# Indirect DMAs in groups of two, each group held in POOL's sequencer by a no-op, without drains

**Profiler page.** One profiled execution on the slowest core, in us unless ns is written; L12 is line 12 of the kernel. 1 busy time (PEld: TensorE's weight loads), 2 busy tenths in 40 slices (PEclk: granted clock), 3 DMA queues, 4 the chain that ended last, 5 costly groups with the idle time before them and its releaser, 6 DMA issues.

```text
span 5018.1 us, 28173 instructions
## 1 busy us (share of the span) xinstructions
PE 2170.6 (43%) x7631; PEld 912.4 (18%) x7631; DVE 2254.2 (45%) x3946; ACT 1178.5 (23%) x1734; POOL 2431.5 (48%) x2473
## 2 busy tenths in 40 slices
PE   0611278885456465556553143436564322000015
PEld 0211133332122121212111011112222111000014
DVE  8899867763336263635346531315140102101235
ACT  0300145552223232323222121224243312000001
POOL 0000162656653626161636666662636554777562
PEclk9955589987677676777766576678686656555557
DMA  3200044432223222322313221212122212011124
GB/s 87 39 1 0 21 73 76 74 71 46 37 52 65 37 61 46 64 41 46 61 19 68 35 49 28 56 34 63 41 68 55 64 34 87 10 24 22 31 47 145
DMA packets 652065, 247.84 MB, mean 49 GB/s; under 512 B 552276, under 2 KB 632708, under 8 KB 649476
## 3 DMA queue, kind: packets, MB, share of 16 engines
q1 hardware_dynamic: 573988, 216.76, 18.3%
q0 software_dynamic: 77920, 29.29, 5.8%
HBM read 152.68 MB, written 91.71 MB: 49 GB/s over the span
## 4 chain that ended last, share of the span: by engine, by line
PE 23%; another core or an unknown queue 20%; DVE 19%; issue 16%; POOL 8%; DVEq 7%; ACT 5%; DMA 2%; SPq 1%; ACTq 0%; POOLq 0%
POOL ring L790 8%; DVE res L1298 4%; PE ps L887 4%; DVEq L1300 4%; PE ps L877 2%; PE ps L991 2%; PE ps L902 2%; PE ps L1002 2%; PE ps L1013 1%; DVE res L1633 1%; DMA arena<-xnT 1%; PE ps L1052 1%; DVE arena L1659 1%; PE ps L950 1%
## 5 line engine op out<-in xcount | busy, mean ns | idle before, releaser
L790 POOL DMA_INDIRECT ring<-table,src_i x2048 | 2004.7, 979 | 1587.0 <-issue 883.0
L887 PE MATMUL ps<-arena,w 64*128 64x448 f32 x896 | 293.8, 740 | 441.5 <-issue 197.9
L754 POOL DMA_INDIRECT ring<-keys_d,place x128 | 138.8, 1084 | 653.8 <-DVEq L1255 589.5
L991 PE MATMUL ps<-arena 64*128 64x512 f32 x800 | 238.5, 710 | 360.2 <-DMA arena<-xnT 221.6
L1013 PE MATMUL ps<-ident,arena 128*128 128x128 f32 x800 | 156.1, 354 | 466.4 <-issue 272.7
L1805 DVE TENSOR_TENSOR arena<-ps,arena 128x1024 f32<-128x1024 f32 x68 | 83.3, 1225 | 594.9 <-remote 410.8
L902 PE MATMUL ps<-arena,w 128*64 128x448 f32 x896 | 247.7, 683 | 237.3 <-issue 237.3
L1645 DVE TENSOR_TENSOR arena<-arena,ps 128x448 f32<-128x448 f32 x297 | 174.8, 618 | 364.9 <-issue 195.7
L1186 ACT ACTIVATE arena<-ps,arena 128x1024 f32<-128x1024 f32 x200 | 217.0, 1115 | 256.6 <-remote 120.3
L1659 DVE TENSOR_TENSOR_SCAN arena<-ps,carry,arena 128x448 f32<-128x448 f32 x122 | 130.8, 1131 | 320.6 <-issue 178.0
L1105 ACT ACTIVATE ps<-ps,tb 128x448 f32<-128x448 f32 x297 | 171.9, 605 | 359.7 <-PE ps L887 154.9
(11 more groups left out here) (338 smaller groups left out, 3968.8 us busy)
## 6 DMA issues: line engine op xcount, KB each, us to landing
arena<-in_x SPq DMA_DIRECT2D x304, 110.0 KB
ring<-table,src_i POOLq DMA_INDIRECT x2048
partial<-res SPq DMA_DIRECT2D x15, 1536.0 KB
arena<-in_x SPq DMA_DIRECT2D x160, 140.0 KB
outputs_d<-arena SPq DMA_DIRECT2D x32, 512.0 KB
arena<-outputs_d SPq DMA_DIRECT2D x32, 512.0 KB
arena<-xnT SPq DMA_DIRECT2D x100, 128.0 KB
arena<-h_tok SPq DMA_DIRECT2D x50, 256.0 KB
```

Of the source, the lines that this page charges most:

```text
L790: g.indirect_dma_start(out=ring[k % 2][:, j - FROM[k], :], out_offset=None, in_=table[0:GRAPH_NODES, :], in_offset=off(ap=src_i[:, j:j + 1 ...
L887: mm(bank(1 + (2 * i + z) % 3)[:, 0:CHUNK], w2[lower_upper(z), i * P:(i + 1) * P], h1[lower_upper(z), :], start=True, stop=True).then_inc( ...
L991: m = mm(hid[ee % 2][:, z * NT:(z + 1) * NT], fw1[lower_upper(z), ee, :], xf[q][lower_upper(z), :], start=True, stop=True)
```

**Old kernel.**

- time, median of three runs: 4237.11 us (4235.48 to 4243.43)
- the profiled execution's span: 5018.1 us
- PE busy: 2170.6 us (43%)
- DVE busy: 2254.2 us (45%)
- ACT busy: 1178.5 us (23%)
- POOL busy: 2431.5 us (48%), 2473 instructions
- POOL, gathers of the edges, busy: 2004.7 us, 2048 of 979 ns
- software queue of the indirect DMAs: 77920 packets, 29.29 MB, 5.8% of 16 engines
- mean granted clock of TensorE: 0.702

**Reference program.**

```python
h = _L0_tok_ref(x, ...)                       # gated 3x3 patches, per token, 16 images of 56 x 56
h = concatenate([cls_tok, h], axis=1)         # 3137 tokens per image
h = h + _L0_attn_ref(_layernorm(h), ...)      # linear recurrence along the tokens
h = h + _L0_ffn_ref(_layernorm(h), ..., edge_index)

# in _L0_ffn_ref: a graph attention on 16384 nodes and 262144 edges gives each node's gates
e = leaky_relu(a_src[src] + a_dst[dst], negative_slope=0.2)
e_max = segment_max(e, dst)
ee = exp(e - e_max[dst])
denom = segment_sum(ee, dst)
msg = h[src] * (ee / (denom[dst] + 1e-16))[:, :, None]
agg = segment_sum(msg, dst) + b_gat
# then: layernorm, two of four experts by agg, and their gated sum of two-layer networks
```

**Patch.** The groups have two indirect DMAs instead of four. The wait of a group, which stood directly ahead of an indirect DMA, now stands ahead of a no-op that is not fused with another instruction. The drains after fifteen of every sixteen are gone.

```diff
-GROUP = 4
-BURST = 16
-BURSTS_UNTIL = 1536
+GROUP = 2
...
-            def rest(n):
-
-                if n % BURST == BURST - 1 and n < BURSTS_UNTIL:
-                    g.drain()
+            def hold(done, value):
+
+                pool.wait_ge(done, value)
+                g.nop(nofuse=True)
 
             def group_landed(done, n):
 
                 if n % GROUP == 0 and n >= 2 * GROUP:
                     m = n // GROUP
-                    pool.wait_ge(done[m % 2], 16 * GROUP * (m // 2))
+                    hold(done[m % 2], 16 * GROUP * (m // 2))
                 return done[n // GROUP % 2]
...
                     if of >= 0:
-                        pool.wait_ge(nrows[of % 2][half], node_count(of, half, j - GROUP))
+                        hold(nrows[of % 2][half], node_count(of, half, j - GROUP))
...
                 if i % GROUP == 0 and i >= 2 * GROUP:
-                    pool.wait_ge(gath[k % 2][half], (gathered(k) - 16 * SIZES[k]) // 2 + 16 * (i // GROUP // 2 * GROUP))
+                    hold(gath[k % 2][half], (gathered(k) - 16 * SIZES[k]) // 2 + 16 * (i // GROUP // 2 * GROUP))
                 elif i % GROUP == 0 and k:
-                    pool.wait_ge(gath[1 - k % 2][half], gathered(k - 1) // 2)
+                    hold(gath[1 - k % 2][half], gathered(k - 1) // 2)
                 return gath[k % 2][half]
...
-                rest(k)
...
-                    rest(n)
...
-                    rest(j)
```

**Estimate beforehand.** It took POOL's gathers to set the pace only in the tail, with POOL waiting for scans before it. Its terms, 4237 - 5 + 8 + 13 - 20, gave about 4233 us; it predicted 4230 us, 8 in 10 between 4140 and 4305.

**Effect.** The changed kernel takes 4113.76 us (median of 4 runs, 4108.94 to 4117.33) against 4238.16 us: a ratio of 0.97, 95% interval 0.9686 to 0.9714. It is faster by 124 us.

A forecast was written before the change was run, and what follows sets the result against it.

The forecast's parts named there:

- they stop at gather 1536, ahead of the bound tail, so POOL would mostly wait longer for the scan: likeliest gain 0 to 10 us: Drains in POOL's gather stream: removing them mostly lengthens POOL's waits for the scan, gaining 0 to 10 us.
- The total of the drains: POOL's idle time before 2037 gathers: the excess over plain gaps, about 270 us for 96 drains, some 2.8 us each.
- The slack of 702.6 us: Ahead of the tail: POOL sat idle 702.6 us before its gathers, waiting for the scan to free a ring buffer.
- its way to the faster side: If POOL's slack is what vanished in the 780 us shorter timed run, drains lay on the path: up to 100 us gained.
- Groups of two suffice on quiet queues and lose 5 to 10 us: Tail gathers: landings of 2.8 us fit the 3.75 us allowed; collisions with its few big stores lose 5 to 10 us.
- The no-ops cost 13 us, 0.05 us each: Tail: 256 no-op instructions added to 512 gathers, at an assumed 0.05 us each, cost 13 us.
- The forecast's way to the slower side: Tail groups: a sequencer that no longer runs ahead over the no-op, 0.3 us for each group; slower had chance 0.33.
- Fewer gathers in flight let PE's loads through and gain 20 us: PE's idle time before L991, 360.2 us: a twentieth to a tenth of 221.6 us ended by xnT loads, 11 to 22 us.
- A rival that fell: Theory B of the experiments: other engines resume only at POOL's pauses, so drains out alone gives 4250 to 4500 us; no chance given.

**Why the prediction was right or wrong.**

The prediction said 4230 us, with a range from 4140 to 4305 us; its sum came to no clear change, though it gave faster the largest of its three chances, 0.40. The kernel took 4113.76 us against 4238.16, below the range.

**The main cause.** From the first gather on, the indirect DMAs that POOL issues set the time of the kernel, and the drains stood in that stream. With the drains out and nothing else changed the kernel took 3976.57 us against 4238.98 us, 262 us less. The other half of the change costs: groups of two with no-ops and the drains kept took 4346.27 us, 107 us more than before. The change gains the drains' 262 us and gives 137 back: 77 for the smaller groups, 60 for the no-ops. That leaves the 124 to 125 us measured.

**The step that failed: "they stop at gather 1536, ahead of the bound tail, so POOL would mostly wait longer for the scan: likeliest gain 0 to 10 us".** The total of the drains was near, partly by luck. The forecast read 270 us of idle time for the 96 drains among the gathers, some 2.8 us each. But 2.8 us is the whole gap at a drain, 2.5 more than a plain one, and with the drains out the idle time before the gathers fell by 243.3 us (911.4 to 668.1). The drains among the searches and scatters, which the forecast left out, gave back another 31.7 us there. The failure was to take their time for hidden. The slack of 702.6 us, in which POOL waited for scans, came from one profiled execution of 5018.1 us, while the timed runs took 4237 us. Profiled again, the kernel spans 4240.8 us and POOL waits for no scan; 12 scans wait for gathers instead, 1064.6 us, 6 of them ahead of the tail. The warning was in sight: 780 us of span that no timed run has, and 702.6 us of slack. The prediction named this as its way to the faster side, but kept it out of its sum and priced it at "up to 100 us". With POOL the path from the first gather on, the price was nearly its own reading of 270 us: 262 us.

**Groups of two suffice on quiet queues and lose 5 to 10 us: right mechanism, mis-sized.** In the tail the 512 last gathers took 674.4 us in groups of two with plain waits and 659.2 us in groups of four, 15 us more. But the same price had to be paid for all gathers, and ahead of the tail landings beside loads and stores take 4 us and more, past the 3.75 us allowed: the first 1536 gathers lost 58 us (2099.6 against 2041.5). In all 77 us by the timed medians. It was sized for a tail alone because the rest was thought to be slack, the same error again.

**The no-ops cost 13 us, 0.05 us each: wrong in kind.** The 0.05 us was an assumption that no run shows: a no-op itself lasts 0.02 us in the chain of waits, and 600 no-ops in groups of four cost 1.4 us, within the spread. In groups of two they cost 60 us, since a group whose landing is late starts 0.74 us after it instead of 0.26, and since more groups are then late (144 gaps over 0.45 us before gathers instead of 77). The forecast's way to the slower side had this, a sequencer that no longer runs ahead over the no-op, at 0.3 us for each group and in the tail; it is about 0.5 us, for late groups only, and mostly ahead of the tail. The Trainium skill, Perfetto Trace Analysis, section DMA Instruction — SWDGE (GPSIMD), has an ordinary indirect DMA wait for its semaphores in a wait queue while the sequencer goes on to the next instruction; section Sequencer-only Instruction (DRAIN, etc) has such an instruction wait in the sequencer itself, which decodes the next one only after it. The two starts, 0.26 us and 0.74 us after the landing, agree with that.

**Fewer gathers in flight let PE's loads through and gain 20 us: wrong.** PE's idle time ended by these loads is 250.7 us in groups of four without drains and 250.0 us in the change, in groups of two: the number in flight did not move it. Nor would it have shown in the time: in the change the chain of waits that ended last runs over gathers and their landings from the first gather to the last.

**A rival that fell.** In the first profile ACT, DVE and PE sat idle for 10 to 20 us at a time while POOL streamed, and often went on near drains. Read as a cause, it makes the drains useful, and the kernel without them slower, 4250 us or more. It took 3976.57 us. Most of these stalls belong to the odd execution: DVE had 39 of them there from the first gather to the 1537th, 8 when the same kernel was profiled again, and 6 with the drains out.

**What to carry to other kernels.**

Compare the span of a profiled execution with the timed runs before reading slack from it. Here they differed by 18%; POOL's own pace (gaps, durations) survived that, but who waits for whom did not. Here a second profile settled it.

When one engine's stream of indirect DMAs sets the time, a pause in it counts nearly in full (274.8 us of POOL's idle time gone, 262 us of time): try it without drains first. Let enough DMAs be in flight for the late landings, not for the quiet ones, and keep the wait on the DMA itself instead of on a no-op in front of it.

**What the runs showed of the hardware.**

- A drain in POOL's stream of indirect DMAs costs 2.5 us of pace: a gap of 2.8 us instead of 0.30. The drain itself lasts 9.8 us at the median, and at the median 6 gathers start while it lasts: it begins while POOL's earlier gathers are still to be worked off. The next gather starts 0.7 us after its end.
- A gather of 128 rows of 96 bytes takes POOL 0.94 us and 0.30 us of gap. It lands some 2.3 to 2.4 us after its start in a quiet stretch, 3.5 to 5 us in many places beside other traffic, and up to 7.7 us on the changed kernel's chain of waits, most of those over 6 us beside a store of a scan's result. The Trainium skill, DMA: Bandwidth & Descriptors, section Anatomy of one DMA — SWDGE (gpsimd) path, gives a fixed cost of about 2.0 us; the quiet landings here are near it.
- An execution can be 18% longer than all timed ones, with nearly the same busy time of POOL (2431.5 against 2456.0 us) and DVE (2254.2 against 2243.9 us), so that all of their excess is idle time; PE was busy 2170.6 us against 1929.8, at a mean granted clock of 0.702 against 0.743. What set it off isn't shown here.
